# Column numbers and zeros of the first layer in a PSUM bank instead of SBUF

### What does this kernel compute?

```python
h = jnp.maximum(_layernorm(x, axis=-1), 0.0)
xw = h @ W
deg = jax.ops.segment_sum(ones, dst, num_segments=n)
dinv = jnp.where(deg > 0, jax.lax.rsqrt(deg), 0.0)
msg = xw[src] * (dinv[src] * dinv[dst])[:, None]
x = x + relu(jax.ops.segment_sum(msg, dst, num_segments=n) + b)
```

### What does the change do?

A PSUM bank, `ps_iota`, gets the column numbers 0 to 127 in float32 and one column of zeros. The one-hot comparisons read it in place of `iota` in SBUF, and the rank scans read the column of zeros, broadcast, in place of the float16 `zeros_h` in SBUF.

```diff
             ps_sort = [[ps1(f"ps_sort{n}{m}", [P, 512]) for m in range(2)] for n in range(2)]
+            ps_iota = ps1("ps_iota", [P, 512])
...
                 nc.vector.tensor_copy(iota_h[:, :], iota[:, 0:512])
+                nc.vector.tensor_copy(ps_iota[:, 0:P], iota[:, 0:P])
+                nc.vector.memset(ps_iota[:, P:P + 1], 0.0)
...
                 def one_hots(buf, lanes):
 
-                    return nc.vector.tensor_tensor(buf, iota[:, 0:P].unsqueeze(1).to_broadcast([P, SPAN, P]),
+                    return nc.vector.tensor_tensor(buf, ps_iota[:, 0:P].unsqueeze(1).to_broadcast([P, SPAN, P]),
                                                    lanes.unsqueeze(2).to_broadcast([P, SPAN, P]), ALU.is_equal)
...
                                 nc.vector.tensor_tensor_scan(ps_run[part][:, 0:TILES[part]], ohb[n % 2][:, PARTS[part]],
-                                                             zeros_h[:, 0:TILES[part]], first[:, part, ds(b, 1)],
+                                                             ps_iota[:, P:P + 1].to_broadcast([P, TILES[part]]), first[:, part, ds(b, 1)],
                                                              ALU.add, ALU.add).then_inc(rank_step, 1)
```

### Where does the old version spend its time?

How to read it: one execution, slowest core, us unless ns; L and a number is a source line. 1 busy time by engine, 2 the same in 40 slices (tenths; PEclk the granted TensorE clock), 3 DMA queues, 4 the chain that set the end, 5 groups by cost and what they waited for, 6 DMA issues and landing times. The chain is left out here.

```text
span 2540.4 us, 39855 instructions
## 1 busy us (share of the span) xinstructions
PE 1701.5 (67%) x9620; PEld 1383.2 (54%) x9621; DVE 1784.3 (70%) x4807; ACT 1078.2 (42%) x3048; POOL 1763.1 (69%) x1772
## 2 busy tenths in 40 slices
PE   8963444777776777777787666666666676676661
PEld 8953433555554555455565655555655665565551
DVE  6668888766666776666767666666666666666667
ACT  8414444776767676766674111111111111111113
POOL 0017777777777777777745777777777777777765
PEclk9997666888898889888898888888888878978885
DMA  2021111111111111111113333333333333333341
GB/s 84 0 58 45 45 45 47 50 48 49 51 50 51 51 50 50 51 49 50 49 27 124 104 105 104 105 104 105 104 105 103 105 103 103 104 105 104 102 98 51
DMA packets 84223, 186.36 MB, mean 73 GB/s; under 512 B 27773, under 2 KB 41213, under 8 KB 84069
## 3 DMA queue, kind: packets, MB, share of 16 engines
q0 software_dynamic: 68096, 167.88, 24.2%
q1 hardware_dynamic: 16101, 18.19, 2.2%
HBM read 173.11 MB, written 12.85 MB: 73 GB/s over the span
## 5 line engine op out<-in xcount | busy, mean ns | idle before, releaser
L278 POOL DMA_INDIRECT rows<-y_tab,idx x832 | 869.1, 1045 | 342.7 <-issue 342.4
L1173 POOL DMA_INDIRECT kv_rows<-kv_tab,kv_idx x864 | 827.5, 958 | 274.6 <-issue 205.7
L1330 PE MATMUL ps_q<-q,hotT 128*128 x1744 | 314.7, 336 | 204.3 <-ACT hotT L1292 202.5
L755 ACT ACTIVATE sort_v<-sort_t,staged,minus 128x128 f16<-128x128 f16 x914 | 360.6, 480 | 150.2 <-PE ps_sort L852 148.6
L1330 PEld LDWEIGHTS ps_q<-q,hotT 128*128 128x128 f32 x1744 | 265.6, 233 | 258.5 <-issue 258.5
L593 DVE TENSOR_SCALAR sort_v<-iota_h,staged 128x128 f16<-128x128 f16 x748 | 246.8, 330 | 184.8 <-PE ps_sort L852 184.5
L810 PE MATMUL ps_sum<-rows,hot 128*128 128x128 f32 x1664 | 258.7, 321 | 173.4 <-DMA rows<-y_tab,idx 157.5
L852 PE MATMUL ps_sort<-sort_hi,sort_v 128*128 128x496 f16 x1662 | 363.7, 377 | 0.0
L810 PEld LDWEIGHTS ps_sum<-rows,hot 128*128 128x128 f32 x1664 | 248.3, 235 | 189.7 <-issue 146.2
L1196 DVE TENSOR_TENSOR prod<-ps_q,kv_rows 128x512 f32<-128x512 f32 x216 | 149.3, 691 | 274.6 <-DMA kv_rows<-kv_tab,kv_idx 274.4
L1308 ACT ACTIVATE msg<-attc 128x32 f32<-128x32 f32 x216 | 49.5, 229 | 663.2 <-DVE attc L1208 663.2
(11 more groups left out here) (233 smaller groups left out, 2051.1 us busy)
## 6 DMA issues: line engine op xcount, KB each, us to landing
kv_rows<-kv_tab,kv_idx POOLq DMA_INDIRECT x864, 2.8
rows<-y_tab,idx POOLq DMA_INDIRECT x832
kv_tab<-kv SPq DMA_DIRECT2D x12, 512.0 KB, 2.9
x<-x_in SPq DMA_DIRECT2D x1, 3328.0 KB, 15.1
out<-h SPq DMA_DIRECT2D x12, 256.0 KB, 2.0
y_tab<-h SPq DMA_DIRECT2D x1, 1088.0 KB, 6.6
y_tab<-h SPq DMA_DIRECT2D x1, 960.0 KB, 5.5
y_tab<-h SPq DMA_DIRECT2D x1, 704.0 KB, 4.1
```

The lines of the kernel that those rows point to most:

```text
L278: pool.indirect_dma_start(out=rows[:, k * SPAN + n, :], out_offset=None, in_=y_tab, in_offset=bass.IndirectOffsetOnAxis(ap=idx[:, k, n:n + ...
L755: last = nc.scalar.activation(to[:, k % 2, m, :], sort_t[:, k % 2, m, :], ACT.Relu, bias=staged[:, v, c:c + 1], scale=minus[:, v, c:c + 1])
L1173: pool.indirect_dma_start(out=rows[:, u, k, :], out_offset=None, in_=kv_tab, in_offset=bass.IndirectOffsetOnAxis(ap=idx[:, u, k:k + 1], ax ...
L1330: last = nc.tensor.matmul(ps_q[u % 2][:, k, :], hotT[:, u % 2, k, :], q[:, ds(buckets[k], 1), :], start=True, stop=True)
```

### What were the times without the change?

| | |
|---|---|
| median of three runs | 2537.47 us (2533.03 to 2538.47) |
| span of the profiled execution | 2540.4 us |
| VectorE busy | 1784.3 us (70%) |
| GpSimd busy | 1763.1 us (69%) |
| TensorE matmuls busy | 1701.5 us (67%) |
| ScalarE busy | 1078.2 us (42%) |

### What was expected?

The prediction took GpSimd's issuing of 832 gathers to bound the first layer. Gains of 43 us (sorting stretch) and 14 us (rank scans), less 3 us for PSUM reads, made 54 us: 2483 us, 8 times in 10 between 2466 and 2508.

### What happened to the run time?

The kernel now needs 2.9% less time.

The changed kernel takes 2463.93 us (median of four runs, 2461.61 to 2465.06), the kernel before 2536.05 us beside it. The ratio is 0.9711, 95% interval 0.97 to 0.9723: 72 us or 2.9% faster.

A forecast was written before the change was run, and what follows sets the result against it.

The forecast's parts named there:

- The bound and the mechanism: First layer: it ends when GpSimd's last gather is issued; one-hots and scans stop holding GpSimd up once one stream comes from PSUM.
- The sorting stretch: 520 to 1300 us: 590 issues, busy for 600.2 us, fall to 0.945 us each, 43 us to gain; VectorE can follow.
- The rank scans: 200 to 425 us: 157 issues hold 29 us of excess; VectorE becomes the bound, so half counts, 14 us.
- Issues outside both stretches: First-layer gathers outside 200 to 425 and 520 to 1300 us: the prediction's sum has no term for them.
- the whole excess: All 832 first-layer issues: mean 1.045 us against 0.945 undisturbed, 83 us in all.
- Slower reads from PSUM: VectorE's reads from PSUM: slightly longer, some 3 us taken off the sum of 57 us.

### Why was the prediction wrong?

**The main cause of the measured outcome.** GpSimd's issue of an indirect DMA is held up while VectorE runs an operation that reads two streams from SBUF, and it isn't while one of the two comes from PSUM. The 832 issues of the first layer set the layer's end, GpSimd waits for nobody between them (342.7 us idle before, 342.6 after), and their busy time fell from 869.1 to 793.0 us: 76 of the 72 to 79 us by which the kernel is faster (median 2536.05 to 2463.93, profiled span 2540.4 to 2461.8). With the other input of the comparisons (`rel`, the destinations) in PSUM, the column numbers left in SBUF and the scans as before, the ratio to before was 0.978; with only the column numbers in PSUM it was 0.980; so it is the number of SBUF streams and not which of them. With only the scans' zeros in PSUM it was 0.988. The one-hots themselves took 1.22 us in all kernels.
**The bound and the mechanism: right.** The prediction said that the first layer ends when its last gather is issued and that the hold-ups by one-hots and scans would go. Both held. What failed is a step in between, on the rank scans.

**The sorting stretch: 43 us forecast, 37 measured.** The forecast took every issue down to 0.945 us. They came to 0.954 (535.39 us for 561), so (1.017 - 0.954) x 590 = 37 us. A little hold-up is left: over the whole layer 27 issues still take over 1.0 us, with 5.1 us of excess. The longest, 1.70 us, began inside another two-input operation whose inputs are both in SBUF; most others began in VectorE's short operations with one tensor input, which the change leaves as they were.

**The rank scans: 14 us forecast, 29 measured. This is the step that failed.** The prediction took the excess there as 29 us and counted half, since VectorE, busy for 192.7 of 225 us, "becomes the bound there". All of it was won: (1.130 - 0.946) x 157 = 29 us, VectorE was busy for 208.9 of 225 us, and GpSimd waited for nothing. The worry was right about the pace: in the changed kernel VectorE needs 41.6 us for a body of 32 issues in this stretch and GpSimd 40.0. This could have been worked out beforehand. In the kernel before, a body took 32 x (1.130 + 0.30) = 46 us, of which VectorE was busy for 192.7 / 225 x 46 = 39 us; it also waited up to 2.6 us a body for table entries; and undisturbed issues need 32 x 1.25 = 40 us. What the prediction left out is that a slower VectorE costs nothing until GpSimd's lead is used up. The stretch has five bodies, and GpSimd may be one body, 40 us, ahead. VectorE reaches its first copy of the sorting stretch 219 us after its first one-hot, where five bodies of issues take 200 us, and the lead took these 19 us up. It did so narrowly, which the prediction's numbers couldn't tell: with more work added for VectorE, so that it reached the sorting 12.4 us later, GpSimd waited 8.8 us, and at 22.0 us later it waited 17.7. So VectorE was about 4 us from making GpSimd wait.

**Issues outside both stretches: nothing forecast, 10 measured.** The prediction worked out the whole excess, 83 us, but then summed over 747 of the 832 issues. The other 85, between and beside the two stretches, gave 76.1 - 37 - 29 = 10 us.

**Slower reads from PSUM: 3 us forecast, none measured.** The one-hots went from 1.220 to 1.216 us, the scans of 440 columns from 1.134 to 1.126.

Together: 43 + 14 + 0 - 3 = 54 us forecast, 37 + 29 + 10 = 76 us measured on the issues. The range's lower edge, 2466 us, stood for 71 us, less than the excess of 83 that the prediction had itself read.

### What carries over to other kernels?

When GpSimd issues the DMAs that set the time, look for issues that take longer than the shortest ones and set them beside what VectorE does at their start. If it is an operation with both inputs in SBUF, move one of them, the smaller or constant one, into a spare PSUM bank: here it cost two small operations at the start and gave back nearly all of the excess. Before halving a gain for an engine that "becomes the bound", compare its time per round, waits included, with the new floor of the round (here 41.6 against 40.0 us), multiply the difference by the number of rounds, and ask whether the lead of the other engine takes it up.

### What did the runs show of the hardware?

- An issue that begins inside an operation with two streams from SBUF ends 0.81 to 0.82 us after that operation, or takes its usual 0.94 us where that is later. In the kernel before, an issue at 708.03 us, inside a one-hot that ended at 708.79, ended at 709.60. Now and then the next such operation catches it as well.
- So hold-ups depend on phase. With the one-hots in PSUM and the scans not, the issues that began inside a scan took 1.48 us on the mean in place of 1.26, and an issue in the rank stretch still took 1.101 us on the mean against 1.133; with the scans in PSUM and the one-hots not, it took 0.986.
- The predicated copy, with its data in PSUM and its mask in SBUF, holds up no issue: 0.95 us on the mean before the change, too.
- The second layer of the kernel before shows the same. The 13 issues that began inside `msg<-kv_rows,msg`, both inputs in SBUF, took 1.18 us on the mean; the 11 inside `prod<-ps_q,kv_rows`, one input in PSUM, took 0.95. Its own one-hots (`kv_hot`, both inputs in SBUF) cost it little, 0.98 us on the mean, since they take 0.68 us and the issues begin near their end.
- Two streams from SBUF are not the only cause: in the kernel before, an issue at 419.86 us that began inside a conversion of 0.36 us from int32 to float32, one SBUF tensor in and out, took 1.01 us and ended 0.82 us after it. Such cases are small: with one issue of 1.70 us inside a two-input operation, they make up the 5.1 us that the change leaves.
- Loading 17 table entries a body into VectorE's registers took longer with entries of 16 bits than of 32: the wait ahead of the next operation rose from at most 2.6 to at most 4.5 us, with the same instructions in the loop. In the kernel before it cost nothing (ratio 0.9997). In the changed one the span was 11 us longer (2472.6 against 2461.8 us, on another chip; the ratio of 0.9736, interval 0.9706 to 0.9765, doesn't tell it from 0.9711), 8.8 us of which are a wait of GpSimd: VectorE has too little slack there to take it.
